# Four taps in two products of half the columns: a convolution fed by shifted copies

## The diff under test

The convolution of a tile of 128 channels splits into two halves of 64. A half's channels lie twice in `pk`: as they are on partitions 0 to 63, and shifted by one token on 64 to 127, so that one product adds two taps; two products for each half make the four taps, and each writes 64 rows of the bank. Four DMAs per tile fill `pk` from `pj`, issued on SyncE's queue. The rings of `dt` and `dt*u` hold two tiles in place of three, which makes the room for `pk`. In the lists of a step the state sum `y` stands first, it stood near the end; the convolution stands after the other products; some steps of `REST`, `HID_AT`, `CONV_AT` are others. Of the very last unit, VectorE weighs the second half of the states in GpSimd's place.

```diff
 REPS = 4
+DTS = 2
 RING = 6
...
-REST = {"wo": [3, 3, 6, 8], "q": [2], "k": [1], "en": [5, 9, 10, 11], "at": [10, 12, 14, 14],
-        "xt": [13, 13, 14, 15], "av": [15, 17, 19, 19], "qt": [18, 20, 22, 23], "ff": [19, 22, 23, 25]}
-REST_BESIDE = {"q": [22], "k": [22], "en": [23, 23, 26, 27], "at": [26, 27, 28, 29], "wp": [27, 28, 29, 30]}
-REST_AFTER = {"wo": [3, 4, 5, 6], "xt": [5, 6, 7, 8], "av": [6, 7, 8, 9], "qt": [9, 10, 11, 12],
-              "ff": [10, 11, 12, 13]}
-
-HID_AT = [5, 9, 11, 13, 14, 17, 19, 22]
-CONV_AT = [9, 10, 13, 14, 17, 18, 21, 24]
+REST = {"wo": [3, 3, 6, 7], "q": [1], "k": [1], "en": [5, 9, 9, 10], "at": [9, 11, 14, 14],
+        "xt": [13, 13, 13, 17], "av": [15, 17, 19, 19], "qt": [18, 20, 22, 23], "ff": [19, 22, 23, 24]}
+REST_BESIDE = {"q": [22], "k": [22], "en": [23, 24, 25, 26], "at": [26, 27, 29, 30], "wp": [27, 29, 29, 30]}
+REST_AFTER = {"wo": [3, 3, 4, 6], "xt": [5, 6, 7, 8], "av": [6, 7, 8, 9], "qt": [9, 10, 11, 12], "ff": [10, 11, 12, 15]}
+HID_AT = [6, 9, 11, 12, 14, 16, 20, 22]
+CONV_AT = [9, 10, 13, 14, 16, 18, 22, 24]
 DT_AT = 25
...
             keys.extend((kind, kb, i) for i, at in enumerate(table.get(kind, ())) if at == g)
+    if g % 4 == SUM_AT and 0 <= n - 1 < NB * NE:
+        keys.append(("y", (n - 1) // NE, (n - 1) % NE))
     if after and g == (B_AT if b >= 0 else 27):
...
         keys.append(("z", (n + 2) // NE, (n + 2) % NE))
-    if after and b >= 0:
-        keys.extend(("c", b + 1, i) for i, at in enumerate(CONV_AT) if at == g)
     if after:
...
         rest(b, REST_BESIDE, ("q", "k", "at", "en", "wp"))
+    if after and b >= 0:
+        keys.extend(("c", b + 1, i) for i, at in enumerate(CONV_AT) if at == g)
     if after and g == DT_AT:
...
         keys.append(("ws", 0, 0))
-    if g % 4 == SUM_AT and 0 <= n - 1 < NB * NE:
-        keys.append(("y", (n - 1) // NE, (n - 1) % NE))
     if after and b >= 0:
...
         hs = sb("hs", [P, 2, NE, T])
-        steps = sb("steps", [P, 3, 2, T])
+        steps = sb("steps", [P, DTS, 2, T])
         rep = sb("rep", [P, REPS, 2, T])
...
         pj = sb("pj", [P, T])
+        pk = sb("pk", [P, 2, T])
         dA = sb("dA", [P, 2, NJ, T])
...
         s_act_c = sem("act_constants_loaded")
+        s_pk = sem("conv_taps_loaded")
         s_wx = sem("wx_loaded")
...
                 src = w_conv[i] if kind == "c" else w_in[i + (NE if kind == "g" else 0)]
-                sp.dma_start(Win[:, n % 3], src).then_inc(s_win[n % 3], 16)
+                dst = Win[:, n % 3, 0:2, :] if kind == "c" else Win[:, n % 3]
+                sp.dma_start(dst, src).then_inc(s_win[n % 3], 16)
             def load_xT(b):
...
                     sp.dma_start(rep[32 * c:32 * c + 32, u % REPS],
-                                 steps[32 * q:32 * q + 32, n % 3]).then_inc(s_rep[u % REPS], 16)
+                                 steps[32 * q:32 * q + 32, n % DTS]).then_inc(s_rep[u % REPS], 16)
+            def shift_taps(b, i):
+                n = NE * (b - 1) + i
+                product_read(sp, ("h", b, i))
+                if n:
+                    product_done(sp, ("c", (n - 1) // NE + 1, (n - 1) % NE))
+                else:
+                    sp.wait_ge(s_prep, 1)
+                for m in range(2):
+                    half = slice(64 * m, 64 * m + 64)
+                    sp.dma_start(pk[0:64, m, :], pj[half, :]).then_inc(s_pk, 16)
+                    sp.dma_start(pk[64:128, m, 1:T], pj[half, 0:T - 1]).then_inc(s_pk, 16)
             load_w(0)
...
                         load_w(wuse.index(key) + 3)
+                for key in items(b, g):
+                    if key[0] == "h" and key[1]:
+                        shift_taps(*key[1:])
                 if scanned and g == 2 and b + 1 < NB:
...
                 else:
-                    for h in range(NH):
-                        pool.wait_ge(s_scan, NH * u + h + 1)
-                        s = st[:, u % RING, JH * h:JH * h + JH, :]
-                        nc.gpsimd.tensor_tensor(s, s, Cb[:, JH * h:JH * h + JH, :], ALU.mult).then_inc(s_p, 1)
+                    pool.wait_ge(s_scan, NH * u + 1)
+                    s = st[:, u % RING, 0:JH, :]
+                    nc.gpsimd.tensor_tensor(s, s, Cb[:, 0:JH, :], ALU.mult).then_inc(s_p, 1)
             rows = []
...
                 if n:
-                    product_done(act, ("c", (n - 1) // NE + 1, (n - 1) % NE))
+                    act.wait_ge(s_pk, 64 * n)
                 nc.scalar.copy(pj[:], ps).then_inc(free, 1)
...
                 ps, free = full(("z", b, e))
-                if n >= 3:
-                    act.wait_ge(s_dA, NJ * NQ * (n - 2))
-                    act.wait_ge(s_du, n - 2)
-                nc.scalar.activation(steps[:, n % 3, 0, :], ps, ACT.Softplus, bias=bdt[:, e:e + 1]).then_inc(free, 1)
+                if n >= DTS:
+                    act.wait_ge(s_dA, NJ * NQ * (n - DTS + 1))
+                    act.wait_ge(s_du, n - DTS + 1)
+                nc.scalar.activation(steps[:, n % DTS, 0, :], ps, ACT.Softplus, bias=bdt[:, e:e + 1]).then_inc(free, 1)
             def exps(u, j):
...
                 hidden_ready(dve, b, e)
-                if n >= 3:
-                    for v in range(NQ * (n - 3), NQ * (n - 2)):
+                if n >= DTS:
+                    for v in range(NQ * (n - DTS), NQ * (n - DTS + 1)):
                         dve.wait_ge(s_rep[v % REPS], 64 * (v // REPS + 1))
-                V.tensor_tensor(steps[:, n % 3, 1, :], steps[:, n % 3, 0, :], hs[:, b % 2, e, :],
+                V.tensor_tensor(steps[:, n % DTS, 1, :], steps[:, n % DTS, 0, :], hs[:, b % 2, e, :],
                                 ALU.mult).then_inc(s_du, 1)
...
                                          ALU.mult, ALU.add).then_inc(s_scan, 1)
+            def weigh_last_states():
+                u = NB * UNITS - 1
+                spread_read(dve, "sc", u, NH - 1)
+                dve.wait_ge(s_scan, NH * (u + 1))
+                dve.wait_ge(s_p, NH * u + 1)
+                s = st[:, u % RING, JH:NJ, :]
+                V.tensor_tensor(s, s, Cb[:, JH:NJ, :], ALU.mult).then_inc(s_p, 1)
             def weight_scales():
...
             dve.wait_ge(s_conv_c, 32)
+            link(V.memset(pk[:, :, 0:1], 0.0))
             link(V.memset(dA[:, :, :, 0:1], 0.0))
...
                     unit(UNITS * b + g + 1)
+                if UNITS * b + g + 1 == NB * UNITS - 1:
+                    weigh_last_states()
                 if b == -1:
...
                         pe.wait_ge(s_win[n % 3], 16 * (n // 3 + 1))
-                        product_read(pe, ("h", kb, i))
+                        pe.wait_ge(s_pk, 64 * (NE * (kb - 1) + i + 1))
                         ps, done = bank_of(key)
-                        for k in range(KC):
-                            mm = nc.tensor.matmul(ps[:, k:T], Win[:, n % 3, k, :], pj[:, 0:T - k],
-                                                  start=k == 0, stop=k == KC - 1)
+                        for k in range(0, KC, 2):
+                            for m in range(2):
+                                mm = nc.tensor.matmul(ps[64 * m:64 * m + 64, k:T],
+                                                      Win[:, n % 3, k // 2, 64 * m:64 * m + 64],
+                                                      pk[:, m, 0:T - k], start=k == 0, stop=k == KC - 2)
                         mm.then_inc(done, 1)
...
         return v.reshape(-1, P).T
-    taps = np.zeros((NE, P, KC, P), np.float32)
+    taps = np.zeros((NE, 2, 64, 2, P), np.float32)
     for k in range(KC):
-        taps[:, range(P), k, range(P)] = a["attn_conv_kernel"][:, 0, KC - 1 - k].reshape(NE, P)
+        w = a["attn_conv_kernel"][:, 0, KC - 1 - k].reshape(NE, 2, 64)
+        for m in range(2):
+            taps[:, k % 2, range(64), k // 2, range(64 * m, 64 * m + 64)] = w[:, m]
+    taps = taps.reshape(NE, P, 2, P)
     arrays = {
```

## What the kernel has to compute

```python
proj = jnp.einsum('blh,he->bel', input_states, W_in)          # 2 x 1024 channels
hidden, gate = jnp.split(proj, 2, axis=1)
x = conv_general_dilated(hidden, conv_kernel, ...)[..., :l]    # 4 taps, each channel by itself
hidden = silu(x + conv_bias)
dt, Bm, Cm = split(hidden^T @ W_x, [128, 144])
dts = softplus(dt @ W_dt + b_dt)
dA = exp(dts * -exp(A_log));  dBu = dts * Bm * hidden
state = dA * state + dBu                # scan over the 512 tokens
y = (sum_n state * Cm + hidden * D) * silu(gate)
x = layernorm(x + y @ W_out)
x = layernorm(x + softmax((x Wq + bq)(ctx Wk + bk)^T) ... )
x = layernorm(x + quantized_linear(x))
```

## Where the time went without the edit

| what | value |
|---|---|
| time, median of 3 | 1060.97 us |
| profiled execution | 1060.82 us, span of its trace 1059.0 us |
| VectorE busy | 984.8 us (93%) |
| TensorE busy | 864.7 us (82%) |
| ScalarE busy | 806.3 us (76%) |
| GpSimd busy | 734.5 us (69%) |
| TensorE in the third, fourth batch of steps (337 to 560, 560 to 780 us) | 193.37 of 223, 189.42 of 220 us |
| VectorE in the same | 213.39 of 223, 210.43 of 220 us |
| VectorE, 115 to 337 us | 222.00 of 222 us |
| chain that ended last, by engine | VectorE 32%, issue 31%, TensorE 18%, ScalarE 13% |
| copy of one unit's steps to `rep` | 2.4 us from issue to landing |
| VectorE waiting before `dBu` for such a copy | once, 1.9 us |

### One profiled run, no edit

One profiled execution on the slowest core, in us unless ns is written; L12 is line 12 of the kernel. 1 busy time (PEld: TensorE's weight loads), 2 busy tenths in 40 slices (PEclk: granted clock), 3 DMA queues, 4 the chain that ended last, 5 costly groups with the idle time before them and its releaser, 6 DMA issues.

```text
span 1059.0 us, 10554 instructions
## 1 busy us (share of the span) xinstructions
PE 864.7 (82%) x3078; PEld 352.8 (33%) x3088; DVE 984.8 (93%) x813; ACT 806.3 (76%) x1222; POOL 734.5 (69%) x260
## 2 busy tenths in 40 slices
PE   8955788876899899977699899967799576767895
PEld 3321233321344343322244344432234242323432
DVE  3699999999999999899999999899999999999747
ACT  4486788876778898998767898997876886986424
POOL 1057777777787766688778866588778867878443
PEclk9988799888899999978899999989799879878998
DMA  6255444554743344343744544344743443244001
GB/s 197 78 125 133 102 120 129 122 132 115 196 126 88 101 129 119 80 116 102 231 125 100 129 120 109 79 106 130 213 115 90 133 106 90 70 129 110 1 0 40
DMA packets 58473, 120.08 MB, mean 113 GB/s; under 512 B 12208, under 2 KB 18480, under 8 KB 58416
## 3 DMA queue, kind: packets, MB, share of 16 engines
q1 hardware_dynamic: 57696, 119.34, 43.0%
q10 hardware_dynamic: 720, 0.08, 0.1%
HBM read 48.07 MB, written 4.19 MB: 49 GB/s over the span
## 4 chain that ended last, share of the span: by engine, by line
DVE 32%; issue 31%; PE 18%; ACT 13%; DMA 2%; SPq 2%; POOL 2%; DVEq 0%; POOLq 0%; ACTq 0%
DVE st L784 21%; PE dense L897 10%; DVE dBu L776 7%; ACT dA L553 4%; PE dense L944 3%; ACT L553 2%; DMA rep<-steps 2%; PE dense L975 2%; SPq L357 1%; POOL st L447 1%; ACT L543 1%; DVE dense L880 1%; DVE xsc L840 1%; PE dense L926 1%; PE dense L919 1%
## 5 line engine op out<-in xcount | busy, mean ns | idle before, releaser
L447 POOL TENSOR_TENSOR st<-st,Cb 128x2048 f32<-128x2048 f32 x127 | 649.4, 5113 | 266.8 <-DVE dBu L776 265.9
L784 DVE TENSOR_TENSOR_SCAN st<-dA,dBu 128x1024 f32<-128x1024 f32 x256 | 570.1, 2266 | 0.4 <-ACT dA L553 0.4
L553 ACT ACTIVATE dA<-rep,Aneg 128x511 f32<-128x511 f32 x512 | 328.2, 710 | 53.7 <-DVE st L784 49.4
L776 DVE TENSOR_TENSOR dBu<-rep,Bb 128x1024 f32<-128x1024 f32 x256 | 305.2, 1236 | 1.9 <-DMA rep<-steps 1.9
L897 PE MATMUL dense<-xTs,Win 128*128 128x512 f32 x504 | 237.0, 617 | 7.9 <-ACT wide L558 5.1
L944 PE MATMUL dense<-st,sel 128*32 128x512 f32 x1024 | 139.2, 691 | 57.7 <-POOL st L447 57.0
L897 PEld LDWEIGHTS dense<-xTs,Win 128*128 128x128 f32 x504 | 99.8, 200 | 137.5 <-issue 136.8
L897 PE MATMUL dense<-wide,hs 128*128 128x512 f32 x256 | 114.7, 601 | 1.9 <-DVE hs L750 1.0
L553 ACT ACT_TABLE_LOAD x78 | 100.1, 1283 | 9.7 <-DVE st L784 8.5
L975 PE MATMUL dense<-pj,Win 128*128 128x512 f32 (+1 forms) x192 | 87.6, 599 | 1.7 <-ACT pj L529 0.9
L944 PEld LDWEIGHTS dense<-st,sel 128*32 128x32 f32 x1024 | 33.4, 124 | 158.3 <-issue 89.8
(11 more groups left out here) (120 smaller groups left out, 778.7 us busy)
## 6 DMA issues: line engine op xcount, KB each, us to landing
rep<-steps SPq DMA_DIRECT2D x512, 128.0 KB, 2.4
Win<-w_in SPq DMA_DIRECT2D x64, 256.0 KB, 2.9
wide<-w_out SPq DMA_DIRECT2D x4, 2048.0 KB, 9.7
Win<-w_conv SPq DMA_DIRECT2D x24, 256.0 KB, 2.9
xTs<-xT SPq DMA_DIRECT2D x3, 1024.0 KB, 5.7
x<-x SPq DMA_DIRECT2D x3, 1024.0 KB, 8.5
out<-x SPq DMA_DIRECT2D x12, 256.0 KB, 2.0
wide<-w_x SPq DMA_DIRECT2D x4, 640.0 KB, 5.0
```

The costliest lines, as they stand in the source:

```text
L447: nc.gpsimd.tensor_tensor(s, s, Cb[:], ALU.mult).then_inc(s_p, NH)
L553: nc.scalar.activation(dA[:, u % 2, j, 1:T], rep[:, u % REPS, 0, 1:T], ACT.Exp, scale=Aneg[:, u % UNITS, j:j + 1]).then_inc(s_dA, 1)
L776: V.tensor_tensor(dBu[:, j, :], rep[:, u % REPS, 1:2, :].to_broadcast([P, JH, T]), Bb[:, j, :], ALU.mult).then_inc(s_mul, 1)
L784: V.tensor_tensor_scan(st[:, u % RING, j, :].rearrange("p j t -> p (j t)"), dA[:, u % 2, j, :].rearrange("p j t -> p (j t)"), dBu[:, j, :] ...
```

## Forecast, written ahead of the run

VectorE was taken to set the pace, so only its idle time behind TensorE and the end could be won: 1061 - 11 (middle batches) - 3.5 (end) + 1 (new waits) = 1047.5 us, between 1036 and 1058 us.

## Measured

The kernel now needs 1.4% less time.

| kernel | median, us | runs | ratio to the kernel before, 95% interval |
|---|---|---|---|
| before | 1061.23 | 1060.91 to 1062.39 | |
| changed | 1047.19 | 1043.84 to 1048.6 | 0.986 (0.9847 to 0.9874) |

The changed kernel is 14.0 us faster.

The account below looks back on a forecast made before the run.

Parts of the forecast that it names:

- The convolution: On TensorE, two halves of 64 columns run side by side: about 44 us less, some 15 us in three batches.
- The middle batches: VectorE's waits for the state sum and linear layer's product in the middle batches: of 16.5 us, 11 us saved.
- The end: Last steps: of a 6.1 us wait and about 1.1 us from sharing the last weighing, 3.5 us saved; early projection limits.
- New waits: Waits for the shifted copies, or for products held up behind the sums: 1 us lost.
- The rival: SyncE's queue delays step copies, VectorE stalls before `dBu`, 1.5 us, 24 tiles, 36 us: about 1082 us; slower 0.08.
- The pace and the ring: VectorE, busy 93% of the span, gapless in the first batch, sets the pace; the two-tile ring should cost nothing.

## Looking back

### Why the prediction was right in its sum and wrong in its cause

The time was forecast as 1047.5 us and measured as 1047.19 us. The steps that make it up were off, and that their errors cancelled was luck.

**The main cause.** Most of the 14 us rest on the order of TensorE's work, 5.9 us on the shorter convolution. With the convolution of before put into the changed lists the kernel took 1053.07 us, 9 us faster than the kernel before; with the new convolution in the lists of before it took 1082.14 us, 20 us slower. In the changed lists the place of the state sum is what counts: with the sum alone put back near the end of its step the kernel took 1078.02 us, 31 us more, and with the convolution of before 1077.99 us, 25 us more than without that move. In one step the states were ready by 169.7 us in either order; the sum ran at 169.45 us when first and at 179.56 us when late, and VectorE then stood 6.30 us. Sum and step tables belong together: the changed tables put projections and convolutions into the steps of the sum, so that with a late sum they are 16 us slower than the kernel before (1077.99 against 1061.93 us, both with the old convolution; the late place of the convolution, the two-tile ring and the shared last weighing are in the 16 us too). What the sum's place would be worth with the tables of before stays open. The new convolution's 5.9 us need its late place: put ahead of the projection it lost 15.8 us, the old one 2.4 us.

**The convolution (the step that failed).** The prediction took two halves of 64 columns for half the time, 44 us less on TensorE, and counted 11 us in the middle batches on that relief and on the sum going first, without parting them. Its busy time fell from 87.6 to 57.2 us, 30.4 us, as seven of the 24 convolutions ran at a lower clock behind a wait. The idle time ahead of it rose from 1.7 to 32.0 us: together 89.3 and 89.2 us, so against the kernel before what stands behind it in TensorE's order was not relieved. Of the 32.0 us, 13.3 us are waits for ScalarE, which the old convolution has in the changed lists as well (13.7 us); the other 18.7 us are put down to its copies and weights (the old one waits 1.4 us for weights). What kept this from costing time is that the sum no longer waits behind that gap. Against the old convolution in the same lists (98.3 us busy and 15.1 us idle ahead of it) there is a relief, and it shows on ScalarE, which waits 8.4 us at the `Silu` behind the convolution in place of 27.9 us. Busy and idle time of the convolution do not set the kernel's time by themselves: with the old convolution early in the changed lists they were 87.3 and 3.6 us, and the kernel took 1055.51 us, 8.3 us more than the changed one.

**The middle batches (337 to 780 us).** Forecast 11 us saved; VectorE's waits there fell from 18.4 to 5.5 us, 12.9 us.

**The end.** Forecast 3.5 us, by the sum going first and by sharing the last weighing. Measured 6.1 us, and neither was needed for it. With the sum late in the changed step tables that wait was absent too, and with the tables and the sum of before it was there, 6.20 us: it is enough that the early projection left that step. Whether the sum first would have been enough with the tables of before was not measured. The shared weighing won nothing, 50.1 and 50.3 us from the last scan to the end. The step that failed is the one that had TensorE's early projection take back half of it.

**New waits.** Forecast 1 us; 5.2 us came, 4.3 us of them in `dBu`, 3.1 us where it runs into GpSimd's weighing (4.86 us for a pair, twice, against 3.29 and 3.28 us before), 0.7 us at the start and 0.2 us after the last scan. The step that failed is the one that had the new waits come from copies or sums and put them at 1 us.

So the errors are 1.9 and 2.6 us too little gain against 4.2 us too little cost.

**The rival.** SyncE's queue was feared to delay the copies to `rep`. It did not: VectorE's wait there is 2.0 us, once, against 1.9 us. But the copies of the new convolution did delay TensorE: with it in the lists of before the kernel took 20 us longer, by TensorE's order and not by `dBu`, whose wait was 1.9 us there too.

**The pace and the ring.** VectorE had no gap from 115 to 337 us before the change, and has none after it. No wait at the two-tile ring appears in the trace.

### What to carry to other kernels

Where engines go through fixed lists, put first the work that the busiest engine waits for, and last what itself waits for a DMA; here a late sum cost 25 to 31 us and the faster product won 6 us. Where something that the busiest engine waits for stands behind a product, count the product together with the idle time ahead of it: a product that halves can put the wait for its inputs' transfers into the order that it stands in. Idle time with nothing urgent behind it costs little, as the 32.0 us here show. Make the change of order and the change of the product each by itself, for a sum that fits says little about its terms.

### What the runs showed of the hardware

Two products of 64 columns do run side by side. In the changed kernel 17 of 24 convolutions took 1.93 or 1.94 us from first start to last end, near half of the 3.65 us (87.6 us / 24) of before. "Tiles operate independently", says the Trainium skill, TensorEngine Tiling (Array Packing), section Tiling Modes; the trace agrees.

The other seven took 3.16 to 3.68 us, and each of them had TensorE idle for 2.54 to 3.72 us just ahead, three waiting for copies or weights and four for ScalarE. The windows of the changed kernel (us from:to, length, busy time of PE, PEld, DVE, ACT, POOL, granted clock, DMA share, GB/s) show one without such a wait and two with one:

```profile
176.60:178.60 2.00, 2.00 (x10) 0.57 (x9) 2.00 (x4) 1.82 (x2) 0.17 (x2) 1.00 0.01 4
182.90:186.00 3.10, 3.10 (x8) 0.67 (x8) 3.10 (x3) 3.08 (x6) 1.81 (x2) 0.59 0.86 215
453.30:456.90 3.60, 3.55 (x9) 0.99 (x10) 3.57 (x5) 2.27 (x4) 2.86 (x2) 0.55 0.00 0
```

The granted clock is 1.00 (2.4 GHz) in the first and 0.59 and 0.55 in the others, so mostly at the 1.2 GHz level; in all seven slow ones it was 0.50 to 0.59. The DMA engines were busy 0.86 in one of the two shown and 0.00 in the other, so it is not their traffic. The full-width convolution shows the same in the changed lists: 6.34 us behind an idle time of 3.47 us at a clock of 0.57, 3.59 us without one at 1.00. Such a wait thus costs twice, as idle time and as a slower product behind it; by an estimate, at 1.93 us each the 24 convolutions would have taken 46.3 us and not 57.2 us, and 41.3 us would have been saved.

VectorE's `dBu` did not share with GpSimd but stood until it was done: 4.86 us for a pair that takes 2.36 us, while the scans beside the next weighing kept their 4.45 us. The Trainium skill, SBUF — State Buffer, section Who interferes with whom, says that a VectorE instruction with two SBUF inputs contends with a GpSimd instruction that reads SBUF, and in its section Summary: rules for kernel authors that the second one to issue blocks fully until the first is done. The trace agrees for `dBu`, which reads `rep` and `Bb` in SBUF: it started at 445.71 us, GpSimd ended at 448.34 us, and the pair ended 2.2 us after that.
